# Feed-forward stages of a macaron layer: rows turned at an earlier tile, next gate ahead of the last down tiles, row adds on GpSimd

## The chip, the cores and the metric

One core of a Trainium2 chip runs the whole program. The metric is the device time of one execution in microseconds, the median of three runs of the kernel before; times and rows of the trace are those of one profiled execution.

## What is computed

A layer of the form feed-forward, attention, feed-forward on x of shape 4 x 512 x 256 in float32 (B, T, C in the kernel; B = 4 chunks of T = 512 rows).

```python
def ffn(x):                                   # HID = 704
    gate = silu(qlinear(x, wq_gate, s_gate))  # W = (wq - 128) * s, one scale for each output row
    up = qlinear(x, wq_up, s_up)
    return qlinear(gate * up, wq_down, s_down)
x = x + 0.5 * ffn(layernorm(x))
x = x + attention(layernorm(x))   # 16 heads of 16, 4 of keys/values, rope, causal
x = x + 0.5 * ffn(layernorm(x))
```

## The kernel before

All of x stays in SBUF as the tile X (16 tiles of 128 rows). Each engine has its own program, one after the other in order; the order of the work is written out by hand, and engines wait for each other through semaphores (h_done, hl_done, x_done and so on). A number in float32 is held as a high part and a low part (xh and xl, hh and hl, guh and gul, ...) so that products are exact enough; the high part is a copy on ScalarE, the low part a subtraction on VectorE or GpSimd. The low parts of the integer weights are zero here, and a branch leaves out their products: split3 (L422) then issues two matmuls for a product, and three for the projections.

**A feed-forward stage** goes over four chunks c of 512 rows (`stage` is 0 or 2; `n` is the running number, c or c + 4), and a chunk over HT = 6 tiles i of 128 hidden rows (the last has 64 for gate and 64 for up in one). For a tile:

- TensorE: gate(n, i) and up(n, i) into gu_bank (four PSUM banks, so two tiles), 4 matmuls of 512 columns each; L424 and L426 in the rows. gate waits for hf of tile i - 2.
- ScalarE: silu to sg (L1163), and, one tile later, the high part hh of hf (high_h, L1171).
- VectorE: hf = up * scale * silu(gate) (hidden, L864).
- GpSimd: hl, the low part of hf (low_h, L1392).
- TensorE: down(n, i), eight matmuls of 256 columns (L424 and L428 with dh in the rows), two tiles behind, into the two banks down_bank. It waits for hl.

After the last tile VectorE does add_down (L841): for each half p of the chunk it scales down_bank to `delta` (L850) and adds delta to the rows in X (L855), which raises x_done. down(n, 0) of the next chunk waits for x_done, as down_bank is then free. In the chunk before, TensorE issues down 4 at the chunk's end and down 5 behind gate/up 0 of the next chunk.

**The next chunk's rows** need: row statistics (L775, L782) and row sums (L788, L791) on VectorE, deviation on GpSimd (L1344 to L1347), normalize to xn on VectorE (L801), 8 transposes on TensorE (transpose_x, L461) into tr_bank, xh on ScalarE (L1089) and xl on VectorE (L807). Statistics and sums stand behind hidden(n, 1), xn behind hidden(n, 3), the transposes behind gate 5 (in front of down 3), xl behind hidden(n, 5). There is one pair xh, xl. Chunk B - 2 of the first stage has them one tile later each.

**First stage, first batch.** The attention's first batch is prepared in the first stage. Constants FIRST_... name for each step a place (chunk, tile): its statistics in chunk 1, its xn (into xa, which is ytok) at (2, 1), turned at (2, 3) into xah and xal (in qst), projections of keys and values at (2, 4), queries at (2, 5) and (3, 1), V at (3, 0). SyncE swaps halves of q_raw to q_swap by DMA (L347), GpSimd (keys and second half of the queries; L1374, L1376, L1379) and VectorE (first half of the queries; L872 to L877) rotate, ScalarE takes high and middle parts (L1109, L1113), GpSimd the remainder (rest_q, L1383) and the low part (low_q, L1387). SyncE then writes the parts to DRAM (L354) and reads them back expanded to kst (L359) and qst (L367); its queue takes these in the order swaps, keys written and read, queries 1 written and read, queries 2 written and read. The high and low parts of the projections' weights (split_projections, L1361) stand behind tile 3 of chunk 0.

**Attention** starts with scores (L618) and their maxima on VectorE (L975); the exponentials are on ScalarE (L1235). Its end (drain) already does most of chunk 0 of the second feed-forward, with rows of chunk 1 turned in it. Then chunks 1 to 3 of the second stage follow; on VectorE, ScalarE and GpSimd chunks 1 and 2 are a register loop (Fori). SyncE stores each chunk when x_done says so (L416).

## Time and profile before

| what | value |
|---|---|
| three runs, us | 401.44, 403.85, 404.28; median 403.85 |
| the profiled execution, us | 406.99, of them span 405.2 |
| mean granted clock of TensorE in it | 0.954 of full speed |
| TensorE busy | 350.5 us, 87% of the span, 2360 matmuls |
| VectorE busy | 277.6 us, 69% |
| GpSimd busy | 216.1 us, 53% |
| ScalarE busy | 214.0 us, 53% |

The first feed-forward runs from about 19 to 107 us of the span, the attention from there to about 320 (its drain, mixed with the second feed-forward, to 338), the second feed-forward to 398. In the rows PE is TensorE, DVE VectorE, ACT ScalarE, POOL GpSimd and SPq the DMA issues of SyncE; L with a number is the line in the kernel. Matmuls overlap, so the distance of two starts, not the duration shown, is what one costs in a row of them.

### The profile page before, as it was taken

What the parts mean: (1) busy time and instruction counts of PE and PEld (TensorE: products, weight loads), DVE (VectorE), ACT (ScalarE), POOL (GpSimd) and SP (SyncE); (2) the same over time, 40 slices, a digit from 0 to 9 for tenths busy, and PEclk for the clock granted to TensorE, in tenths of its full rate; (3) what the DMA queues carried; (4) which work ended last, traced back from release to release, by engine and by line L of the source; (5) the groups of instructions that cost most, each with busy time, mean ns of one, the idle gap of its engine ahead of it and who ended that gap; (6) DMA issues with size and microseconds to landing.
All of it is one profiled execution on the core that took longest, in us unless ns stands there. A gap on an engine that the chain in (4) does not pass through costs nothing.

```text
span 405.2 us, 6752 instructions
## 1 busy us (share of the span) xinstructions
PE 350.5 (87%) x2360; PEld 236.3 (58%) x2375; DVE 277.6 (69%) x570; ACT 214.0 (53%) x385; POOL 216.1 (53%) x252
## 2 busy tenths in 40 slices
PE   1787999999377777999889998999999999898991
PEld 1776878787244433554465544654464588676781
DVE  4864589868668775588767887788863355868632
ACT  2657244556212665676646776476656834343450
POOL 6128265568904689277792887822223333535451
PEclk9999899999769697999999999999999999999996
DMA  8900000013551435115342053411000000101011
GB/s 263 287 2 1 0 2 0 14 41 106 188 161 26 145 105 157 27 45 182 106 157 58 25 173 104 157 40 42 3 1 4 2 1 2 52 2 52 0 54 55
DMA packets 24307, 28.79 MB, mean 71 GB/s; under 512 B 5072, under 2 KB 20432, under 8 KB 24272
## 3 DMA queue, kind: packets, MB, share of 16 engines
q1 hardware_dynamic: 24272, 28.33, 23.2%
q8 instruction: 21, 0.34, 0.4%
q14 instruction: 14, 0.11, 0.1%
HBM read 13.44 MB, written 11.53 MB: 62 GB/s over the span
## 4 chain that ended last, share of the span: by engine, by line
PE 29%; POOL 20%; DVE 12%; issue 6%; ACT 6%; DMA 4%; SPq 3%; POOLq 0%; another core or an unknown queue 0%; DVEq 0%; ACTq 0%
PE bank L424 7%; PE bank L662 5%; POOL hl L1392 5%; PE bank L426 4%; DMA q_swap<-q_raw 4%; DVE mneg L975 4%; PE bank L647 3%; POOL parts L1374 3%; POOL q_swap L1376 3%; PE bank L428 3%; PE bank L618 3%; POOL xn L1355 3%; POOL q_swap L1379 3%; ACT pT L1235 3%; SPq L373 2%
## 5 line engine op out<-in xcount | busy, mean ns | idle before, releaser
L975 DVE TENSOR_REDUCE mneg<-bank 128x1 f32<-128x384 f32 (+3 forms) x176 | 106.7, 635 | 41.0 <-PE bank L623 38.1
L1235 ACT ACTIVATE pT<-bank 128x512 f32<-128x512 f32 x160 | 90.1, 594 | 43.0 <-PE bank L647 42.8
L1392 POOL TENSOR_TENSOR hl<-hf,hh 128x512 fp32r<-128x512 f32 (+1 forms) x48 | 64.7, 1350 | 76.0 <-ACT hh L1171 75.9
L618 PE MATMUL bank<-kst,qst 96*128 96x128 bf16 (+3 forms) x256 | 65.2, 313 | 11.1 <-DMA qst<-expand 7.1
L424 PE MATMUL bank<-xh,guh 128*128 128x512 f32 x176 | 71.6, 407 | 2.0 <-DVE hf L864 1.8
L1441 POOL TENSOR_SCALAR_AFFINE_SELECT pT<-pT 128x512 f32<-128x512 f32 x64 | 39.6, 635 | 56.0 <-ACT pT L1235 56.0
L426 PE MATMUL bank<-xl,guh 128*128 128x512 f32 x176 | 69.4, 394 | 0.0
L647 PE MATMUL bank<-qst,kst 99*128 99x512 bf16 (+3 forms) x256 | 62.0, 307 | 7.2 <-ACT pT L1235 3.6
L864 DVE SCALAR_TENSOR_TENSOR hf<-bank,s_gu,sg 128x512 f32<-128x512 f32 (+1 forms) x48 | 35.7, 746 | 37.4 <-ACT sg L1163 18.5
L424 PE MATMUL bank<-dh,hh 128*128 128x256 f32 (+1 forms) x192 | 51.5, 301 | 8.0 <-POOL hl L1392 7.7
L1171 ACT ACTIVATE hh<-hf 128x512 fp32r<-128x512 f32 (+1 forms) x48 | 30.1, 630 | 48.7 <-DVE hf L864 41.4
L618 PEld LDWEIGHTS bank<-kst,qst 96*128 96x128 bf16 x256 | 22.9, 100 | 53.3 <-DVE mneg L975 26.0
L428 PE MATMUL bank<-dh,hl 128*128 128x256 f32 (+1 forms) x192 | 48.4, 285 | 0.0
L662 PE MATMUL bank<-pT,vtok 128*32 128x128 f32 (+3 forms) x512 | 47.6, 449 | 0.0
L424 PEld LDWEIGHTS bank<-dh,hh 128*128 128x128 f32 (+1 forms) x192 | 36.9, 192 | 15.6 <-POOL hl L1392 12.8
L1163 ACT ACTIVATE sg<-bank,s_gu 128x512 f32<-128x512 f32 (+1 forms) x48 | 32.5, 680 | 23.3 <-PE bank L426 21.8
L424 PEld LDWEIGHTS bank<-xh,guh 128*128 128x128 f32 x176 | 33.5, 190 | 11.6 <-DVE hf L864 2.6
L623 PE MATMUL bank<-causal_b,ident_b 128*128 128x128 bf16 (+1 forms) x161 | 38.4, 239 | 0.0
L428 PEld LDWEIGHTS bank<-dh,hl 128*128 128x128 f32 (+1 forms) x192 | 37.1, 193 | 0.7
L426 PEld LDWEIGHTS bank<-xl,guh 128*128 128x128 f32 x176 | 33.4, 190 | 5.7
L647 PEld LDWEIGHTS bank<-qst,kst 99*128 99x128 bf16 x256 | 20.4, 99 | 22.9 <-ACT pT L1235 12.3
L1374 POOL TENSOR_TENSOR parts<-q_raw,cs 128x512 f32<-128x512 f32 x11 | 14.1, 1282 | 26.7 <-DVE mpart L991 17.3
(140 smaller groups left out, 528.2 us busy)
## 6 DMA issues: line engine op xcount, KB each, us to landing
qst<-expand SPq DMA_DIRECT2D x16, 384.0 KB, 4.0
expand<-parts SPq DMA_DIRECT2D x12, 384.0 KB, 3.0
q_swap<-q_raw SPq DMA_DIRECT2D x24, 128.0 KB, 2.4
expand<-parts SPq DMA_DIRECT2D x12, 256.0 KB, 3.2
out_dram<-X SPq DMA_DIRECT2D x4, 512.0 KB, 3.2
X<-L_attn_x_dram SPq DMA_DIRECT2D x1, 1536.0 KB, 9.3
...
```

What stands on the lines that cost most here:

```text
L424: pe.matmul(acc, ah, bh, start=start, stop=False, skip_group_check=check)
L426: last = pe.matmul(acc, ah, bl, start=False, stop=(stop and al is None), skip_group_check=check)
L428: last = pe.matmul(acc, al, bh, start=False, stop=stop, skip_group_check=check)
L618: pe.matmul(acc[:, keys * a:keys * a + keys], qst[0:QROWS, 4 * g + h, P * j:P * j + P], kst[0:QROWS, b % 2, g, 0:keys], start=(a == 0), st ...
L623: pe.matmul(diagonal, ident_b[:, :], causal_b[:, 0:n, :], start=False, stop=True, skip_group_check=True).then_inc(s_ready, 1)
L647: last = pe.matmul(p_bank[w % P_BANKS][:, col:col + n], kst[0:QROWS + PARTS, b % 2, g, P * kt:P * kt + P], qst[0:QROWS + PARTS, 4 * g + h, ...
L662: last = pe.matmul(pv_bank[VW * h:VW * h + VW, P * kt:T], vtok[:, kt, g, :], pT[:, g % 2, u, col:col + T - P * kt], start=(kt == 0), stop= ...
L864: dve.scalar_tensor_tensor(hf[0:rows, i % 2, :], gu_bank[u][0:rows, :], s_gu[0:rows, s:s + 1], sg[0:rows, i % 2, :], ALU.mult, ALU.mult).t ...
L975: dve.tensor_reduce(mneg[:, g % 2, heads[0]:heads[-1] + 1, j], acc[:, 0:keys * len(heads)].rearrange("p (a k) -> p a k", k=keys), AX.X, AL ...
L1235: act.activation(pT[:, g % 2, i, :], p_bank[w % P_BANKS][:, :], ACT.Exp, scale=float(HD) ** -0.5).then_inc(exp_done, 1)
L1392: pool.tensor_tensor(hl[0:rows, i, :], hf[0:rows, i % 2, :], hh[0:rows, i, :].bitcast(F32), ALU.subtract).then_inc(hl_done, 1)
L1441: pool.affine_select(out=view, in_=view, compare_op=ALU.is_ge, fill=0.0, base=0, pattern=[[0, count], [1, P]], channel_multiplier=-1).then ...
```

## The change

- Adds: VectorE keeps the scaling to delta; there are two delta buffers (the second lies in pT, called raw). GpSimd adds both halves to X, in its queue behind low_h of tile 0 of the next chunk, and raises x_done; after the last chunk it adds the first half, and VectorE the second. down(n, 0) waits for delta_done in place of x_done. The last store is split in two halves of a chunk.
- Order on TensorE: down 4 and down 5 of a chunk both stand behind gate/up 0 of the next one. The rows are turned at tile 4 (in front of down 2 in the second stage and chunk 1 of the first, behind it in chunks 0 and 2). In the last chunk down 2 stands behind gate 5.
- Two pairs of turned rows: even n use xh, xl; odd n use xah, xal.
- VectorE: xn behind hidden(n, 2); xl behind hidden(n, 4); statistics of the chunk after the next one behind hidden 3, its sums behind hidden 4 (behind hidden 4 and 5 in chunk 0 of the first stage).
- ScalarE: high_x at tile 4; high_h waits for the matching down tile of the chunk before, where it waited for all of them.
- First batch: statistics at (1, 2), sums at (1, 3), xn at (1, 5), turned at (2, 0), projections at (2, 1), (2, 2), (2, 3), V at (3, 5); the steps behind them follow. The splits of the projections are spread over tiles. SyncE waits for the last hf of the stage before it reads queries 2.
- xn of the attention's first chunk of turned rows (n = B + 1) moves from the attention into the first stage, at (3, 5); statistics and sums of chunk 2 of the second stage move into the drain.
- The register loops of chunks 1 and 2 are written out.

The diff, cut to its core:

```diff
-FIRST_X_AT = (2, 3)
-FIRST_PROJECT_AT = [(2, 4), (2, 5), (3, 1)]
-FIRST_V_AT = (3, 0)
-FIRST_HIGH_AT = [(3, 0), (3, 2)]
-FIRST_MIDDLE_AT = [(3, 1), (3, 3)]
-FIRST_KV_AT = [(2, 4), (2, 5), (2, 5), (3, 0), (3, 1)]
-FIRST_Q_AT = [(3, 1), (3, 1), (3, 1), (3, 2), (3, 3)]
-SECOND_NORMALIZE_AT = [(0, 0), (0, 1)]
+FIRST_X_AT = (2, 0)
+FIRST_PROJECT_AT = [(2, 1), (2, 2), (2, 3)]
+FIRST_V_AT = (3, 5)
+FIRST_HIGH_AT = [(2, 4), (3, 0)]
+FIRST_MIDDLE_AT = [(3, 0), (3, 2)]
+FIRST_KV_AT = [(2, 2), (2, 2), (2, 2), (2, 4), (3, 0)]
+FIRST_Q_AT = [(2, 5), (2, 5), (2, 5), (3, 1), (3, 2)]
+PROJECTIONS_ACT_AT = [(0, 3), (0, 4), (1, 1)]
+PROJECTIONS_POOL_AT = [(1, 1), (1, 2), (1, 5)]
...
-        delta = sb("delta", [P, 2, C])
+        delta = [sb("delta", [P, 2, C]), raw[:, 0:2 * C].rearrange("p (a c) -> p a c", a=2)]
...
+        def x_parts(n):
+
+            return (xh, xl) if n % 2 == 0 else (xah, xal)
...
+            sp.wait_ge(h_done, PRIMED + HT * B)
...
+            for c in range(B - 1):
                 sp.wait_ge(x_done, PRIMED + 2 * B * X_PER_CHUNK + X_PER_CHUNK * (c + 1))
-                sp.dma_start(out_rows[:, tiles(c, 0, NT), :], X[:, tiles(c, 0, NT), :]).then_inc(stored, 16)
-            sp.wait_ge(stored, 16 * B)
+                store(c * NT, NT)
+            sp.wait_ge(x_done, PRIMED + (3 * B - 1) * X_PER_CHUNK + 1)
+            store((B - 1) * NT, 2)
+            sp.wait_ge(last_half, 1)
+            store((B - 1) * NT + 2, 2)
+            sp.wait_ge(stored, 16 * (B + 1))
...
-                    if added is not None and t % 2 == 0 and not (isinstance(added, int) and added == PRIMED):
-                        pe.wait_ge(x_done, added - X_PER_CHUNK + t // 2 + 1)
+                    if kt == 0 and t % 2 == 0 and n % B > 0:
+                        pe.wait_ge(delta_done, 2 * (n - 1) + t // 2 + 1)
...
                 if at == FIRST_PROJECT_AT[2]:
-                    project_qkv(0, 2, tr_bank[1])
+                    pe.wait_ge(raw_done[0], 1)
+                    project_qkv(0, 2, tr_bank[0])
...
-                late = stage == 0 and c == B - 2
+                early = stage > 0 or c == 1
...
-                    if i == 0 and not (isinstance(c, int) and c == 0):
-                        down(n - 1, HT - 1, low)
-                    if i == 2 and isinstance(n, int) and n == 0:
+                    if i == 0 and c > 0:
+                        for kt in range(HT - (1 if stage and c == 1 else 2), HT):
+                            down(n - 1, kt, low)
...
-                    if stage == 0 and (i < 3 or i == HT - 1):
+                    if stage == 0 and i < 3:
                         first_batch((c, i))
-                    if i == HT - 1 and following is not None and not late:
+                    if i == 4 and following is not None and early:
                         transpose_x(order(stage, c + 1))
-                    if i >= 2:
-                        down(n, i - 2, low, PRIMED + X_PER_CHUNK * (c + stage * B) if i == 2 else None)
-                    if stage == 0 and 3 <= i < HT - 1:
+                    if i == HT - 1 and following is None:
+                        down(n, 2, low)
+                    if i >= 2 and not (i == 4 and following is None):
+                        down(n, i - 2, low)
+                    if stage == 0 and i >= 3:
                         first_batch((c, i))
-                    if i == HT - 1 and late:
+                    if i == 4 and following is not None and not early:
                         transpose_x(order(stage, c + 1))
-                    if i == HT - 1:
-                        down(n, HT - 2, low)
+                if following is None:
+                    down(n, HT - 2, low)
...
-                done = PRIMED + X_PER_CHUNK * stage * B + p
+                done = PRIMED + X_PER_CHUNK * stage * B
                 if p == 0:
                     dve.wait_ge(down_done, PRIMED + HT * n + HT)
                 dve.wait_ge(x_done, X_PER_CHUNK * c + done)
-                dve.tensor_tensor(delta[:, :, :], down_bank[p][:, :].rearrange("p (a c) -> p a c", a=2),
+                dve.tensor_tensor(delta[p][:, :, :], down_bank[p][:, :].rearrange("p (a c) -> p a c", a=2),
                                   sd_half[:, :].rearrange("p (a c) -> p a c", a=1).to_broadcast([P, 2, C]),
                                   ALU.mult).then_inc(delta_done, 1)
-                dve.wait_ge(delta_done, 2 * n + p + 1)
-                rows = X[:, tiles(c, 2 * p, 2), :]
-                dve.tensor_tensor(rows, rows, delta[:, :, :], ALU.add).then_inc(x_done, 1)
+                if n == 2 * B - 1 and p == 1:
+                    dve.wait_ge(delta_done, 2 * n + p + 1)
+                    rows = X[:, tiles(c, 2 * p, 2), :]
+                    dve.tensor_tensor(rows, rows, delta[p][:, :, :], ALU.add).then_inc(last_half, 1)
...
                 def first_batch(c, i):
-                    if c == 1 and i in (2, 4):
-                        for t in (i - 2, i - 1):
-                            tile_stats(0, t)
-                    if (c, i) == (1, 4):
-                        aggregate(FIRST)
-                    if (c, i) == (2, 1):
+                    if (c, i) == (1, 2):
+                        dve.wait_ge(x_done, PRIMED + X_PER_CHUNK)
+                        row_stats(FIRST, 0)
+                    if (c, i) == (1, 3):
+                        row_sums(FIRST, 0)
+                    if (c, i) == (1, 5):
                         for t in range(NT):
                             normalize_tile(FIRST, 0, t, xa)
-                    if (c, i) == FIRST_X_AT:
-                        low_x(FIRST, xah, xal)
+                    if (c, i) == (2, 1):
+                        row_stats(order(0, B - 1), B - 1)
+                        row_sums(order(0, B - 1), B - 1)
                     for step, at in enumerate(FIRST_Q_AT):
                         if (c, i) == at:
                             first_q(step)
-                    if (c, i) == (3, 4):
+                    if (c, i) == (3, 3):
                         row_stats(B + 1, 1)
+                        row_sums(B + 1, 1)
                     if (c, i) == (3, 5):
-                        row_sums(B + 1, 1)
+                        normalize(B + 1, 1)
...
+                    ahead = (stage == 0 and c == 0) or (stage > 0 and c < B - 2)
                     hidden(n, 0)
-                    if before:
-                        for p in range(2):
-                            add_down(stage, c - 1, p)
+                    for p in range(2 if c > 0 else 0):
+                        add_down(stage, c - 1, p)
+                        if p == 0 and stage == 0 and (c, 0) == FIRST_X_AT:
+                            low_x(FIRST, xah, xal)
                     hidden(n, 1)
...
-                    if following is not None and not late:
                         row_stats(nx, following)
                         row_sums(nx, following)
...
                     hidden(n, 2)
-                    if late:
-                        row_stats(nx, following)
-                        row_sums(nx, following)
+                    if following is not None and not first:
+                        normalize(nx, following)
                     if stage == 0:
                         first_batch(c, 2)
                     hidden(n, 3)
-                    if following is not None and not late:
+                    if first:
                         normalize(nx, following)
+                    elif ahead:
+                        row_stats(nx + 1, c + 2)
                     if stage == 0:
                         first_batch(c, 3)
                     hidden(n, 4)
-                    if late:
-                        normalize(nx, following)
+                    if following is not None:
+                        low_x(nx, *x_parts(n + 1))
+                    if first:
+                        row_stats(nx + 1, c + 2)
+                    elif ahead:
+                        row_sums(nx + 1, c + 2)
                     if stage == 0:
                         first_batch(c, 4)
                     hidden(n, 5)
-                    if following is not None:
-                        low_x(nx)
-                    if stage == 0 and c == 1:
-                        row_sums(FIRST, 0)
+                    if first:
+                        row_sums(nx + 1, c + 2)
...
-                        if b == 0 and (slot, i) in SECOND_NORMALIZE_AT:
-                            for t in range(2):
-                                normalize_tile(B + 1, 1, 2 * i + t)
...
             def high_h(n, i):
                 rows = P if i < FULL else REST
                 act.wait_ge(h_done, PRIMED + HT * n + i + 1)
-                if i == 0:
+                if n == B and i == 0:
                     act.wait_ge(down_done, PRIMED + HT * n)
+                elif n > 0 and n != B:
+                    act.wait_ge(down_done, PRIMED + HT * (n - 1) + i + 1)
                 act.activation(hh[0:rows, i, :], hf[0:rows, i % 2, :], ACT.Copy).then_inc(hh_done, 1)
...
-                        if first and i == 3:
-                            split_projections()
+                        if i == 4 and following is not None:
+                            high_x(order(stage, c + 1), x_parts(n + 1)[0])
+                        if stage == 0 and (c, i) in PROJECTIONS_ACT_AT:
+                            split_projections(PROJECTIONS_ACT_AT.index((c, i)))
                         if stage == 0:
                             first_batch((c, i))
-                    if following is not None:
-                        high_x(order(stage, c + 1))
                     high_h(n, HT - 1)
...
+                def add_rows(c, p):
+                    n = c + base
+                    pool.wait_ge(delta_done, 2 * n + p + 1)
+                    rows = X[:, tiles(c, 2 * p, 2), :]
+                    pool.tensor_tensor(rows, rows, delta[p][:, :, :], ALU.add).then_inc(x_done, 1)
+
+                deviations = {(0, 1): 1, (0, 5): 2, (1, 4): FIRST, (2, 1): B, (3, 4): B + 1} if stage == 0 else {(1, 5): 2 * B + 3}
+
+                def chunk(c):
                     for i in range(HT):
                         low_h(c + base, i)
-                        if first and i == 3:
-                            split_projections()
-                        if i == (3 if late else 1) and following is not None:
-                            deviation(order(stage, c + 1))
+                        if i == 0 and c > 0:
+                            for p in range(2):
+                                add_rows(c - 1, p)
+                        if stage == 0 and (c, i) in PROJECTIONS_POOL_AT:
+                            split_projections(PROJECTIONS_POOL_AT.index((c, i)))
+                        if (c, i) in deviations:
+                            deviation(deviations[(c, i)])
                         if stage == 0:
                             first_batch((c, i))
...
+                for c in range(1 if stage else 0, B):
+                    chunk(c)
+                for p in range(1 if stage else 2):
+                    add_rows(B - 1, p)
...
+                    if i == 0:
+                        deviation(2 * B + 2)
```

## Rows read from the trace of the kernel before

**Rows 1.** Stretches; the columns are in the first line
```profile
core 0: us, PE busy (x) PEld busy (x) DVE busy (x) ACT busy (x) POOL busy (x), PEclk, DMA share, GB/s
338.00:358.29 20.29, 18.58 (x103) 14.73 (x101) 14.36 (x26) 8.65 (x14) 8.36 (x9) 1.00 0.08 27
83.82:106.70 22.88, 20.66 (x110) 16.77 (x110) 15.84 (x26) 11.72 (x20) 20.19 (x18) 0.97 0.31 100
106.70:122.20 15.50, 8.03 (x36) 5.18 (x37) 10.61 (x17) 2.32 (x5) 3.85 (x4) 0.61 0.52 153
```

**Rows 2.** TensorE in order of time, second feed-forward (start us, us, what)
```profile
350.11 0.50 PE L424 MATMUL bank<-xh,guh 128*128 128x512 f32 x1 [0.81 <-DVE hf L864]
...
354.56 1.09 PE L461 MATMUL bank<-ident,xn 128*128 128x128 f32 x8 [0.26 <-DVE xn L801]
...
355.41 0.36 PE L424 MATMUL bank<-dh,hh 128*128 128x256 f32 x1
...
357.23 0.39 PE L424 MATMUL bank<-dh,hh 128*128 128x256 f32 x1 [0.64 <-POOL hl L1392]
...
386.42 0.39 PE L424 MATMUL bank<-xh,guh 128*128 128x512 f32 x1
...
388.26 0.28 PE L424 MATMUL bank<-dh,hh 128*128 128x256 f32 x1
...
389.20 0.39 PE L424 MATMUL bank<-xh,guh 128*128 128x512 f32 x1
...
396.61 0.38 PE L424 MATMUL bank<-dh,hh 64*128 64x256 f32 x1 [1.28 <-POOL hl L1392]
```

**Rows 3.** VectorE in order of time, second feed-forward
```profile
345.90 1.39 DVE L775 BATCH_NORM_STATS2 stats<-X 128x6 f32 x4
...
349.30 0.75 DVE L864 SCALAR_TENSOR_TENSOR hf<-bank,s_gu,sg 128x512 f32<-128x512 f32 x1
...
352.15 2.35 DVE L801 TENSOR_SCALAR xn<-X,mean,rstd 128x256 f32 x4
...
357.24 1.27 DVE L807 TENSOR_TENSOR xl<-bank,xh 128x512 fp32r<-128x512 f32 x2
...
362.45 1.63 DVE L855 TENSOR_TENSOR X<-X,delta 128x512 f32 x1 [0.16 <-DVE delta L850]
...
397.84 0.69 DVE L850 TENSOR_TENSOR delta<-bank,sd_half 128x512 f32<-128x512 f32 x1 [3.27 <-PE bank L428]
```

**Rows 4.** GpSimd in order of time, second feed-forward
```profile
346.73 1.30 POOL L1392 TENSOR_TENSOR hl<-hf,hh 128x512 fp32r<-128x512 f32 x1 [3.53 <-ACT hh L1171]
...
362.24 1.29 POOL L1392 TENSOR_TENSOR hl<-hf,hh 128x512 fp32r<-128x512 f32 x1 [2.58 <-ACT hh L1171]
```

**Rows 5.** ScalarE in order of time, second feed-forward, last chunk
```profile
392.08 0.63 ACT L1171 ACTIVATE hh<-hf 128x512 fp32r<-128x512 f32 x1 [1.06 <-DVE hf L864]
...
393.10 0.69 ACT L1163 ACTIVATE sg<-bank,s_gu 64x512 f32<-64x512 f32 x1 [0.39 <-PE bank L426]
```

**Rows 6.** SyncE's DMA issues in order of time
```profile
79.30 13.37 SPq L347 DMA_DIRECT2D q_swap<-q_raw  x6
...
97.10 1.57 SPq L354 DMA_DIRECT2D expand<-parts  x3
...
400.92 0.38 SPq L416 DMA_DIRECT2D out_dram<-X  x1
```

**Rows 7.** GpSimd in order of time, first feed-forward
```profile
35.58 2.39 POOL L1361 TENSOR_TENSOR w3l<-pT,w3h 128x384 fp32r<-128x384 f32 x2
...
83.18 1.29 POOL L1374 TENSOR_TENSOR parts<-q_raw,cs 128x512 f32<-128x512 f32 x1 [1.85 <-DMA q_swap<-q_raw]
...
95.47 1.61 POOL L1387 TENSOR_TENSOR parts<-q_swap,parts 128x512 bf16<-128x512 f32 x1
```

**Rows 8.** TensorE in order of time, first feed-forward and start of the attention
```profile
40.47 0.57 PE L424 MATMUL bank<-dh,hh 128*128 128x256 f32 x1 [2.37 <-POOL hl L1392]
...
112.18 0.58 PE L618 MATMUL bank<-kst,qst 96*128 96x128 bf16 x4 [5.33 <-DMA qst<-expand]
```

86 lines of the change are left out of this document (38 added, 48 removed).

## The prediction

> **What bounds the kernel now.** I read the page first (shares of busy time, the 40 slices, the chain that ended last), then the stretches, then TensorE's waits and the order of time on each engine. The page names TensorE as the busiest engine, but the average hides three kinds of stage. In the two feed-forward stages TensorE is nearly always busy, while the start of the attention is a hole.
>
> [Rows 1] are the stretches. In the second feed-forward the first of two like chunks takes 20.29 us (the other's row repeats it). What is TensorE's own work in a chunk? [Rows 2] show tile 3 of the last chunk without any wait: gate and up (8 matmuls) take 388.26 - 386.42 = 1.84 us, a down tile (8 matmuls) 389.20 - 388.26 = 0.94. The turning of rows (8 transposes) takes 355.41 - 354.56 = 0.85. A chunk has five full gate/up pairs, one lone gate (half a pair), six down tiles and one turning: 9.2 + 0.92 + 5.64 + 0.85 = 16.6 us. So 3.7 us of each such chunk are waits and small gaps. [Rows 2] name the large ones: 0.81 for hf, 0.26 for xn, 0.64 for hl, in that order. The same rows show the end: the last down tile waits 1.28 us for hl.
>
> [Rows 3] tell why hf is late. VectorE does four row statistics from 345.90, then aggregates and sums, and only at 349.30 the next hf: 3.4 us of statistics stand in front of a tile that TensorE waits for. xn of the next chunk then takes 2.35 us from 352.15, in front of hf of tile 4. The statistics, in turn, could start only after VectorE's own adds to the rows. [Rows 4]: GpSimd is idle 3.53 us in front of hl of tile 1 there, for want of hh.
>
> In the first feed-forward the last stretch is different: GpSimd is busy 20.19 of 22.88 us [rows 1]. Then TensorE has 8.03 us of work in 15.5 us, at a granted clock of 0.61 (between the two levels, 1.2 and 2.4 GHz): it waits for the first batch's keys and queries.
>
> **The change, part by part.** *Second feed-forward.* The statistics are taken one chunk ahead and stand behind hf of tile 3, the sums behind hf of tile 4; the rows are turned at tile 4, one tile earlier; the down tiles 4 and 5 of a chunk stand behind the next chunk's gate/up 0; VectorE keeps the two scalings (0.69 each, [rows 3]), and the two adds go to GpSimd. I walk one chunk from the start of gate/up 0 at 0, in this order: gate/up 0 to 1.84, down 4 and 5 of the chunk before to 3.7, gate/up 1 to 5.5, gate/up 2 to 7.4, down 0 to 8.3, gate/up 3 to 10.2, down 1 to 11.1, gate/up 4 to 13.0, turning to 13.8, down 2 to 14.8, gate 5 to 15.7, down 3 to 16.6. VectorE: scaling at 3.8 to 5.2, hf1 at 5.6, hf2 at 7.5, xn 8.2 to 10.6 (at the 2.35 of [rows 3]), hf3 to 11.3, statistics to 13.2 (of the 3.4 above some 1.9, the sums have the rest), hf4 to 14.0, xl (1.27, [rows 3]) to about 15.5 with its wait for xh, sums to 16.9, hf5 to 17.6. xn is ready 2.4 us before the turning, xl 1.1 before the next gate, hf3 long before gate 5. Only hl5 (hf5, then hh at 0.63 [rows 5] and hl at 1.29 [rows 4], with their hand-overs: 19.7) is a little late for down 5, which stands at 16.6 + 1.84 + 0.94 = 19.4: 0.3 us. I leave 0.5 of the 3.7 us as waits and gaps. Two chunks: -6.4. Bounds: -7.4 (all gaps go) to -1.6 (only the 0.81 at hf goes, in either chunk).
>
> GpSimd gets two adds of about 1.29 us in each chunk, the time of its other two-input instruction of that shape [rows 4]. They are queued between hl0 and hl1. Before, 3.53 us were idle there; the adds take 2.6. hl1 is wanted only behind gate/up 3. I cost them at nothing; without that cover it is 2.6 us a chunk.
>
> *Last chunk.* down 2 now stands behind gate 5, so three down tiles and not two cover the chain silu, hf, hh, hl of tile 5. That would be 0.94 us. But hf4 is no earlier, and ScalarE does hh4 before silu5, which sat idle only 0.39 for its gate [rows 5]: -0.4.  Bounds -0.9 to 0.
>
> *End.* From the first scaling to the store's issue it is 400.92 - 397.84 = 3.1 us [rows 3, 6]. Four VectorE instructions become two, then its second add, with GpSimd's first add beside them: 0.69 + 1.29 + some 0.35 for the first half's issue gives about 2.5 to the second issue, and each store is half as large: -0.6. Bounds -1.2 to +0.3 (one more DMA issue of 0.38).
>
> *First feed-forward and the start of the attention.* What ends the hole is a chain [rows 6 to 8]: keys copied (79.30: swap issued), GpSimd's rotation from 83.18, the keys' low part at 95.47 to 97.1, its write issued at 97.10, then keys and queries written and read back, first scores at 112.18. From write to scores: 15.1 us, all SyncE and DMA, and nothing of that is changed. So the question is when the key's low part ends. I walk the new order with the durations above. Chunk 0: the splits of the projections (2.39 for two of the three, [rows 7]) leave GpSimd's queue in front of hl4, so TensorE's 2.37 us [rows 8] go, and with them the half clock behind them: that row's matmul takes 0.57 against 0.39 at [rows 2]. Against that, statistics of chunk 2 stand in front of hf5 of chunk 0: about 1.5 us of wait at down 5. Gate/up 1 of chunk 1 starts near 43.2. At the end of chunk 1 I find another 0.9 us (GpSimd does the deviation of the first batch in front of hl5; VectorE waits for it with that batch's xn), so the first batch's turning is at 60.6 and the key projection at 63.3 to 64.7. With the 3.9 us of swap (83.18 - 79.30) the data are there at 69.3. GpSimd comes to the rotation at 71 behind hl2 (the sums of chunk 3 are in VectorE's queue in front of hf2) and ends it at 75. The remainder stands at tile 4 and ends near 81.4, since ScalarE reaches the high part only behind its turned rows. The low part stands at tile 0 of chunk 3, behind hl0 and both adds of chunk 2; VectorE's three rotation steps of the queries put hf0 at 83.5: hl0 to 85.6, adds to 88.2, low part to 89.9. That is 7.2 us before 97.1. The scores start near 105.0. TensorE's last down tile is at 102 by the same walk, so it is in time. I take -7.2. Bounds: -10 (the last down tile, not the keys, decides: 102.1 for 112.18) and -2 (GpSimd's eight adds, 10.3 us in this stage, eat most of it).
>
> Not in the sum: after the hole the attention is not changed, except that four xn and the statistics of one chunk change places: VectorE is shorter at the start by 1.4 us and longer in the drain by 3.4, where it sat idle at that time. I take 0, bounds -2.5 (clock, below) to +2. Loops written out in place of registers: 0, since the first stage had them written out already; bounds -0.3 to +0.5.
>
> The sum: -6.4 - 0.4 - 0.6 - 7.2 = -14.6; I give back 0.3 for waits of a semaphore at each new hand-over: -14.3. The profiled execution's own time is 406.99 (span 405.2 and 1.8 around it), which gives 392.7. The median of the three runs, 403.85, is 3.1 below it; from there, 389.6.
>
> **What else could go wrong with the adds.** In [rows 3 and 4] VectorE's add at 362.45, beside GpSimd's hl at 362.24, takes 1.63 us, while the scaling of the same size, from PSUM, takes 0.69: two instructions that read SBUF get in each other's way. The adds leave VectorE, where this is paid now, but each of GpSimd's 15 adds can hold up VectorE's xn in turn. At 1.29 us (one GpSimd instruction) for each of the six turnings with adds near them that is 7.7 us. I have paid for some of it with xn at 2.35 us, so it stands as rival 4. The Trainium skill, page "SBUF — State Buffer", section "SBUF: two separate sides", has it as a rule: VectorE with two SBUF inputs or in a two-port mode and GpSimd take one pair of ports for a whole instruction, and the other blocks. By it the result would be rival 4's.
>
> **Rivals.** (1) *GpSimd becomes the bound of the first stage.* For: 20.19 of 22.88 busy before any add [rows 1]. Against: its queue had holes in the chunk before. Then the keys are 3 us and not 7.2 earlier: 389.6 + 4.2 = 393.8. (2) *The attention starts warm.* TensorE's idle time ahead of the first scores (5.33 us, [rows 8]) shrinks to 3 and the granted clock of 0.61 rises; of TensorE's 8.03 us there some 2.5 go: 387.1. (3) *The attention takes the gain back*: the scores are sooner, but the next batch's keys are held by something whose time did not move. Only the second feed-forward and the end count: 389.6 + 7.2 = 396.8. (4) *GpSimd's adds block VectorE's xn*: 397.3, from the 7.7 above. For: 1.63 against 0.69. Against: xn stands 2.4 us ahead of the turning. (5) *Slower: the adds set TensorE's pace.* The two adds stand in front of hl1, and if hl1 comes after gate/up 3, TensorE waits for down 1. By the walk above the second add ends at 6.5 and hl1 at 8.3, and down 1 stands at 10.2: it decides once 1.9 us of delay have gathered in GpSimd's queue. Six chunks have adds in them, at 2.6 us and 0.5 of blocking each: 389.6 + 18.6 = 408.2. Against: the 3.53 us of idle time that the adds fill [rows 4]. (6) *The change does little*: the waits turn into others of the same size, 402 to 406.
>
> **How the numbers follow.** Forecast 0.49, (1) 0.21, (2) 0.10, (3) 0.05, (4) 0.05, (5) 0.05, (6) 0.05. The forecast and (1) to (4) are faster by over 1% (about what a measurement of this kernel tells from no change): 0.90; (6) is within 1%: 0.05; (5) is slower: 0.05. The time is the forecast's, 389.6. The range goes from 384.5 (keys at their bound of -10, and most of the clock's gain) to 397.5 (rivals 3 and 4); left out are (5), (6) and a tail at either end.
>
> **What would show it.** Right: chunks of the second stage at about 17.1 us; no wait of TensorE for hf or xn there; first scores at about 105; GpSimd's adds at 1.3 us; stores issued 2.5 us after the first scaling. Wrong: TensorE waits for hl1 or for xl at gate 0; keys' low part after 94; a wait in the attention that is longer than before. The forecast falls if the first scores do not move, or the chunks stay near 20.

## The result and the profile after

The changed kernel takes 400.9 us (median of 22 runs, 397.95 to 403.97) where the kernel before takes 405.43 in the same comparison (22 runs); the ratio is 0.9902, 95% interval 0.9879 to 0.9925. That is a gain of 4.5 us where 14.3 were forecast: the sign was right, the time of 389.6 was not, and 400.9 lies above the range. The profiled execution has a span of 399.8 us, where the one before has 405.2. In all that follows a time is the median of all executions of a kernel, while a ratio leaves out those executions of either kernel that were over 1.5% above its fastest, so the two do not always divide out.

**Second feed-forward.** VectorE's first scaling of each chunk marks the pace (start us, us, engine, line, what):

```profile
342.40 0.69 DVE L869 TENSOR_TENSOR delta<-bank,sd_half 128x512 f32<-128x512 f32 x1 [0.31 <-PE bank L440]
...
359.76 0.69 DVE L869 TENSOR_TENSOR delta<-bank,sd_half 128x512 f32<-128x512 f32 x1 [1.14 <-PE bank L440]
...
376.75 0.69 DVE L869 TENSOR_TENSOR delta<-bank,sd_half 128x512 f32<-128x512 f32 x1 [1.21 <-PE bank L440]
...
392.41 0.69 DVE L869 TENSOR_TENSOR delta<-bank,sd_half 128x512 f32<-128x512 f32 x1 [3.30 <-PE bank L440]
```

The steps are 17.36, 16.99 and 15.66 us; before they were 20.35, 20.20 and 16.04. From the first to the last it is 50.0 us, before 56.6 (it ended at the 397.84 of [rows 3]). TensorE's waits between them, listed by what it waited for (us in total, times, longest), hold one line:

```profile
PE bank L436 <- POOL hl L1416: 1.4, 3, 0.9
```

The waits for hf and xn of [rows 2] are gone.

**The end.** VectorE, GpSimd and SyncE in order of time:

```profile
393.02 0.68 DVE L869 TENSOR_TENSOR pT<-bank,sd_half 128x512 f32<-128x512 f32 x1
393.73 1.26 DVE L875 TENSOR_TENSOR X<-X,pT 128x512 f32<-128x512 f32 x1
```
```profile
393.18 1.26 POOL L1437 TENSOR_TENSOR X<-X,delta 128x512 f32<-128x512 f32 x1 [2.07 <-DVE delta L869]
```
```profile
394.47 0.92 SPq L420 DMA_DIRECT2D out_dram<-X  x2
```

The two adds lie side by side, and VectorE's takes 1.26 us. The two issues end at 395.39, so the second begins near 395.0, 2.6 us behind the last chunk's first scaling; the one of [rows 6] came 3.1 behind. To the end of the span it is 399.8 - 392.41 = 7.4 us all the same, as before (405.2 - 397.84).

**First feed-forward and start of the attention.** TensorE, against [rows 8]:

```profile
42.32 0.38 PE L436 MATMUL bank<-dh,hh 64*128 64x256 f32 x1 [1.42 <-POOL hl L1416]
...
65.05 1.97 PE L473 MATMUL bank<-ident,ytok 128*128 128x128 f32 x8 [0.96 <-DVE ytok L820]
...
69.28 0.39 PE L436 MATMUL bank<-qst,w3h 128*128 128x512 f32 x1
...
109.97 0.58 PE L436 MATMUL bank<-dh,hh 64*128 64x256 f32 x1 [2.71 <-POOL hl L1416]
...
111.97 0.61 PE L636 MATMUL bank<-kst,qst 96*128 96x128 bf16 x4
```

The first batch's rows are turned at 65.05 (before 72.47) and the first key projection runs at 69.28 (before 77.01), but the first scores stand at 111.97, where [rows 8] have 112.18. Of 7.7 us won at the projection 0.2 are left at the scores. The keys' low part of [rows 7] begins at 94.36, for 95.47, and SyncE issues the keys' write here, for 97.10 in [rows 6]:

```profile
95.56 1.57 SPq L359 DMA_DIRECT2D expand<-parts  x3
```

So the keys are written 1.5 us sooner, where 7.2 were forecast. Why the projection is no earlier than 69.28 shows on VectorE and GpSimd:

```profile
49.74 3.89 DVE L820 TENSOR_SCALAR xn<-X,mean,rstd 128x256 f32<-128x256 f32 x4
53.56 1.40 DVE L793 BATCH_NORM_STATS2 stats<-X 128x6 f32<-128x256 f32 x4
55.08 0.38 DVE L800 BATCH_NORM_AGGREGATE mv<-stats 128x2 f32<-128x6 f32 x4
55.38 0.72 DVE L885 SCALAR_TENSOR_TENSOR hf<-bank,s_gu,sg 128x512 f32<-128x512 f32 x1
```
```profile
49.41 1.22 POOL L1385 TENSOR_TENSOR w3l<-pT,w3h 128x384 fp32r<-128x384 f32 x1
50.59 1.35 POOL L1416 TENSOR_TENSOR hl<-hf,hh 128x512 fp32r<-128x512 f32 x1
51.90 1.26 POOL L1385 TENSOR_TENSOR w3l<-pT,w3h 128x384 fp32r<-128x384 f32 x1
56.84 1.27 POOL L1416 TENSOR_TENSOR hl<-hf,hh 128x512 fp32r<-128x512 f32 x1 [3.68 <-ACT hh L1195]
```

Beside three GpSimd instructions in a row, xn takes 3.89 us. The statistics stand behind it, and the next hf behind them, at 55.38; GpSimd then sits idle 3.68 us for it. Around the first scores, GpSimd's queue runs like this, with ScalarE behind it:

```profile
112.84 1.27 POOL L1437 TENSOR_TENSOR X<-X,delta 128x512 f32<-128x512 f32 x1 [1.57 <-DVE delta L869]
114.06 1.27 POOL L1437 TENSOR_TENSOR X<-X,pT 128x512 f32<-128x512 f32 x1
115.29 1.16 POOL L1407 TENSOR_TENSOR q_swap<-q_swap,parts 128x512 f32<-128x512 f32 x1
117.19 1.16 POOL L1411 TENSOR_TENSOR parts<-q_swap,parts 128x512 bf16<-128x512 f32 x1 [0.74 <-ACT parts L1133]
```
```profile
116.48 0.63 ACT L1133 ACTIVATE parts<-q_swap 128x512 bf16<-128x512 f32 x1 [4.55 <-POOL q_swap L1407]
117.02 1.07 ACT L1266 ACTIVATE xh<-bank 128x512 fp32r<-128x512 f32 x2
```

The last two adds stand in the queue first and wait for their scaling, and the queries' remainder, whose last operand ScalarE has made by 111.93, waits behind them. ScalarE waits 4.55 us for it, and the second batch's xh stands behind ScalarE. The first exponential starts at 136.77 (before 134.29): from the first scores 24.8 us, before 22.1.

### The profile page after: what moved, and what is told of

It reads as the page before. It is cut to its first block, busy times and chain, and to the rows that moved or that the text cites. A ratio compares the mean times of both kernels' runs of the same rounds, so it can differ in the third digit from the quotient of the medians.

```text
span 399.8 us, 6671 instructions
## 1 busy us (share of the span) xinstructions
PE 349.7 (87%) x2375; PEld 240.1 (60%) x2375; DVE 272.2 (68%) x555; ACT 214.2 (54%) x385; POOL 233.7 (58%) x267
## 4 chain that ended last, share of the span: by engine, by line
PE 39%; POOL 18%; DVE 7%; ACT 7%; DMA 6%; issue 5%; SPq 4%; POOLq 0%; DVEq 0%; ACTq 0%
PE bank L436 12%; PE bank L438 8%; PE bank L680 5%; DMA q_swap<-q_raw 5%; PE bank L440 4%; POOL hl L1416 3%; PE bank L665 3%; POOL parts L1398 3%; ACT pT L1259 3%; POOL q_swap L1400 3%; SPq L378 3%; PE bank L636 3%; POOL q_swap L1403 3%; DVE mneg L996 3%; POOL xn L1379 2%
## 5 line engine op out<-in xcount | busy, mean ns | idle before, releaser
L1259 ACT ACTIVATE pT<-bank 128x512 f32<-128x512 f32 x160 | 89.9, 595 | 43.0 <-PE bank L665 42.8
L1416 POOL TENSOR_TENSOR hl<-hf,hh 128x512 fp32r<-128x512 f32 (+1 forms) x48 | 63.1, 1316 | 64.5 <-ACT hh L1195 64.3
L636 PE MATMUL bank<-kst,qst 96*128 96x128 bf16 (+3 forms) x256 | 66.1, 319 | 7.7 <-DMA qst<-expand 3.1
L436 PE MATMUL bank<-dh,hh 128*128 128x256 f32 (+1 forms) x192 | 49.1, 290 | 10.5 <-POOL hl L1416 10.5
L440 PE MATMUL bank<-dh,hl 128*128 128x256 f32 (+1 forms) x192 | 47.3, 281 | 0.0
L641 PE MATMUL bank<-causal_b,ident_b 128*128 128x128 bf16 (+2 forms) x176 | 45.1, 256 | 0.0
L436 PE MATMUL bank<-qst,guh 128*128 128x512 f32 x88 | 36.9, 420 | 0.0
L438 PE MATMUL bank<-qst,guh 128*128 128x512 f32 x88 | 36.4, 414 | 0.0
L436 PE MATMUL bank<-xh,guh 128*128 128x512 f32 x88 | 36.2, 411 | 0.0
L438 PE MATMUL bank<-xl,guh 128*128 128x512 f32 x88 | 34.8, 395 | 0.0
L665 PEld LDWEIGHTS bank<-qst,kst 99*128 99x128 bf16 x256 | 20.0, 98 | 23.4 <-ACT pT L1259 13.2
L820 DVE TENSOR_SCALAR xn<-X,mean,rstd 128x256 f32<-128x256 f32 x32 | 23.0, 780 | 5.4 <-POOL rstd L1371 5.4
```

The costliest lines, as they stand in the source:

```text
L436: pe.matmul(acc, ah, bh, start=start, stop=False, skip_group_check=check)
L438: last = pe.matmul(acc, ah, bl, start=False, stop=(stop and al is None), skip_group_check=check)
L440: last = pe.matmul(acc, al, bh, start=False, stop=stop, skip_group_check=check)
L636: pe.matmul(acc[:, keys * a:keys * a + keys], qst[0:QROWS, 4 * g + h, P * j:P * j + P], kst[0:QROWS, b % 2, g, 0:keys], start=(a == 0), st ...
L641: pe.matmul(diagonal, ident_b[:, :], causal_b[:, 0:n, :], start=False, stop=True, skip_group_check=True).then_inc(s_ready, 1)
L665: last = pe.matmul(p_bank[w % P_BANKS][:, col:col + n], kst[0:QROWS + PARTS, b % 2, g, P * kt:P * kt + P], qst[0:QROWS + PARTS, 4 * g + h, ...
```

## The experiments

Each ratio is to the kernel before in the same comparison, with its 95% interval. The profiled executions of one kernel differ by some 3 us in the first stage (last experiment), so a profile tells here what waits for what, and the medians tell what it is worth.

**1. The remainder in front of the last adds.**

```diff
+                if stage == 0:
+                    rest_q(0, 2)
+                    low_q(0, 2)
                 for p in range(1 if stage else 2):
                     add_rows(B - 1, p)
...
-                rest_q(0, 2)
-                low_q(0, 2)
```

> The kernel after, with one edit: at the end of the first feed-forward GpSimd does the remainder and low part of the second half of the queries (115.29 to 118.35 in the profile after) in front of the two adds of the last chunk (112.84 to 115.33), not behind them. Theory: these adds hold ScalarE, which waits for the remainder in front of the turned rows of the attention's second batch, so the key projection of that batch (120.11) comes 2.0 to 2.5 us sooner and the whole kernel is 2 to 2.5 us shorter than the kernel after, near 398.5. Rival: the start of the attention is paced by the half clock and by VectorE's maxima; then the projection moves but the end does not, and the time stays within 0.5 us of the kernel after.

Measured: 398.55 us (4 runs), ratio 0.9873 (0.9799 to 0.9947). GpSimd in order of time:

```profile
109.44 1.16 POOL L1407 TENSOR_TENSOR q_swap<-q_swap,parts 128x512 f32<-128x512 f32 x1 [0.74 <-ACT parts L1129]
111.33 1.16 POOL L1411 TENSOR_TENSOR parts<-q_swap,parts 128x512 bf16<-128x512 f32 x1 [0.74 <-ACT parts L1133]
112.45 1.27 POOL L1437 TENSOR_TENSOR X<-X,delta 128x512 f32<-128x512 f32 x1
```

From the first scores (109.39) to the first exponential (130.82) it is now 21.4 us for 24.8. But the changed kernel's second profile (experiment 12) has 23.2, so 1.6 of these 3.4 us are no effect of the queue's order; 1.8 are left for it. The way was not the one expected either: the second batch's key projection comes 6.58 us behind the first scores here, and 6.65 in experiment 12, so it is not sooner; what is sooner is shown there. The time of 398.55 lies at the 398.5 expected, but the ratio's interval overlaps the changed kernel's, so what the order is worth is not settled by this run alone.

**2. and 3. The adds back on VectorE, in one stage each.** In the first feed-forward (2, shown), or in the second (3, with stage > 0 in the condition); GpSimd's adds are left out there:

```diff
+                if stage == 0 and not (n == 2 * B - 1 and p == 1):
+                    dve.wait_ge(delta_done, 2 * n + p + 1)
+                    rows = X[:, tiles(c, 2 * p, 2), :]
+                    dve.tensor_tensor(rows, rows, delta[p][:, :, :], ALU.add).then_inc(x_done, 1)
```

> The kernel after, with all row adds of the first feed-forward on VectorE again (second feed-forward as it is). Theory (GpSimd's adds cost the first stage): xn of the four chunks, which takes 3.9, 3.4, 4.3 and 4.3 us in the profile after, goes back to near 2.4, the keys' low part (95.5 us) comes 2 to 3 us sooner, and the attention starts without the 2.5 us of adds ahead of the queries' remainder: 3 to 5 us shorter than the kernel after. Rival: xn is held by the low parts hl, not by the adds, and VectorE gets 0.7 to 1.6 us per add more to do: same or up to 2 us longer.

> The kernel after, with all row adds of the second feed-forward on VectorE again. Theory (the order of the tiles gave the 6.7 us that the second stage won, the adds on GpSimd next to nothing): the stretch from gate/up 0 of chunk 1 to the last scaling (52.0 us after, 59.7 before) stays within 1 us, and the time too. Rival (TensorE no longer waits for the adds, which is what won it): the stretch goes up by 1.4 us or more for each of the three chunks, 3 to 5 us in all.

Measured (2): 402.89 us (10 runs), ratio 0.9977 (0.9939 to 1.0015), slower than the changed kernel's 0.9902. xn still took 4.26, 3.34, 5.34 and 4.29 us: the adds are not what stretches it. That theory fell; the other work that GpSimd does at that time is enough. The adds on GpSimd are worth some 2 to 3 us in this stage (0.9977 - 0.9902 of 405; 0.9977 - 0.9929 against experiment 12, whose interval overlaps this one). Measured (3): 402.17 us (10 runs), ratio 0.993 (0.9887 to 0.9974), which overlaps the changed kernel's. From the first to the last chunk's scaling it is 52.4 us, 2.4 more than with the adds on GpSimd: between the theory (within 1) and the rival (3 to 5). VectorE there:

```profile
360.76 1.19 DVE L875 TENSOR_TENSOR X<-X,delta 128x512 f32<-128x512 f32 x1
...
362.59 0.69 DVE L875 TENSOR_TENSOR X<-X,pT 128x512 f32<-128x512 f32 x1
```

So of the 6.6 us of the second stage 2.4 come from the place of the adds, and the other 4.2 from the rest of the change there (statistics, turning, down tiles, second pair of turned rows), which no run takes apart.

**4. and 5. The second batch's statistics, deviation and turning at their old places**, alone (4), and together with experiment 1 (5):

```diff
-                    if (c, i) == (3, 3):
-                        row_stats(B + 1, 1)
-                        row_sums(B + 1, 1)
-                    if (c, i) == (3, 5):
-                        normalize(B + 1, 1)
+                    if (c, i) == (3, 4):
+                        row_stats(B + 1, 1)
+                    if (c, i) == (3, 5):
+                        row_sums(B + 1, 1)
...
                     for slot, i in STEPS:
+                        if b == 0 and (slot, i) in [(0, 0), (0, 1)]:
+                            for t in range(2):
+                                normalize_tile(B + 1, 1, 2 * i + t)
```

(GpSimd's deviation moves too: behind the stage's last low part in 4, and behind the queries' remainder and low part in 5)

> The kernel after, with the statistics, sums and deviation of the attention's second batch back at the end of chunk 3 and its xn back in the attention. Theory: they delay hf4 and hf5 of the last chunk (statistics in front of hf4, deviation in front of hl5) and the 4.3 us of xn delay the last scaling; without them TensorE's wait of 2.71 us at the last down tile falls below 1.5, but the queries land at about 110.0 anyway, so the first scores move by at most 1.5 us and the total by 0 to 1.5 us. Rival: the place of these steps is what ate the whole gain: 3 us or more shorter than the kernel after.

> The kernel after with both edits of e1 and e4: the low part of the second half of the queries in front of the last adds, and the steps of the attention's second batch back behind the stage. Theory: the two act on different waits (ScalarE's wait in front of the turned rows; hl5 and xn at the end of the last chunk), but the first scores are tied to the queries' landing, so first scores to first exponential is 21 to 22 us as in e1 and the total gains 0 to 1 us on e1. Rival: they remove the same wait; the profile is that of e1. Second rival: with xn of the second batch in the attention again, first scores to exponential goes back to 23.5 as in e4.

Measured (4): 400.71 us (10 runs), ratio 0.9889 (0.9843 to 0.9935): no difference from the changed kernel that can be told. The 2.71 us of wait at the last down tile fall to 1.76, and the first scores then wait for the queries' transfer instead (3.77 us). Measured (5): 402.05 us (4 runs), ratio 0.9889 (0.9808 to 0.9969), inconclusive: the interval holds experiment 1's value and the changed kernel's.

**6. The splits of the projections one chunk earlier**, with experiment 1:

```diff
-        PROJECTIONS_POOL_AT = [(1, 1), (1, 2), (1, 5)]
+        PROJECTIONS_POOL_AT = [(0, 3), (0, 4), (1, 5)]
```

> The kernel of e1, with GpSimd's two splits of the qkv weights at tiles 3 and 4 of chunk 0 in place of tiles 1 and 2 of chunk 1. Theory (unbroken GpSimd work beside xn is what stretches it, not the row adds): xn at about 48 us falls from 4.2 to 3.0 us or less, hf3 behind it comes 1.2 us sooner, and the first batch's rows are turned 0.5 to 1.2 us sooner counted from the first xn (31.2 us in e1). Rival: the splits in chunk 0 delay hl5 there by as much, and nothing moves or TensorE's wait at the last down tile of chunk 0 grows.

Measured: 395.59 us (4 runs, 394.33 to 396.83), ratio 0.9747 (0.967 to 0.9824), the fastest of all. VectorE at the place of the 3.89 us shown above:

```profile
50.09 2.35 DVE L820 TENSOR_SCALAR xn<-X,mean,rstd 128x256 f32<-128x256 f32 x4
```

One GpSimd instruction (50.91, 1.37 us) lies beside it now and not three. The first batch's rows are turned at 63.85. In the profile after, which like this one runs below full clock from 45 to 50 us (0.73 there, 0.79 here), it is 65.05, 1.2 us later; in experiment 1's, at 1.00 in that stretch, it is 63.68. So the 0.5 to 1.2 us of the theory show only against the profile with the like clock. TensorE's waits for hl from 34 to 120 us sum to 7.7 us, where experiment 1 has 9.1. All this is less than the medians differ by (3 us to experiment 1, with intervals that overlap); the rest isn't located, since one profile stands for each kernel.

**7. The first batch's statistics one tile later**, with experiment 1:

```diff
-                    if (c, i) == (1, 2):
+                    if (c, i) == (1, 3):
                         dve.wait_ge(x_done, PRIMED + X_PER_CHUNK)
                         row_stats(FIRST, 0)
```

(the sums and GpSimd's deviation move by a tile as well)

> The kernel of e1, with the statistics of the attention's first batch behind hf3 of chunk 1 and its sums behind xl, one tile later each (deviation one tile later as well). Theory: the 1.8 us of statistics no longer stand in front of hf3, so TensorE's wait of 0.8 us at down 3 of chunk 1 goes; but the deviation comes later, so the first batch's xn does as well, and the turning of its rows moves by less than 0.5 us. Rival: the statistics in front of hf3 set the pace of the chunk, and the turning comes 1 to 2 us sooner.

Measured: 400.25 us (4 runs), ratio 0.9883 (0.9806 to 0.9961), no gain over experiment 1. VectorE:

```profile
63.57 1.38 DVE L820 TENSOR_SCALAR ytok<-X,mean,rstd 128x256 f32<-128x256 f32 x4 [4.68 <-POOL rstd L1371]
```

The deviation now ends behind hl5 and a split, VectorE waits 4.68 us for it, and TensorE 2.87 for the rows. These four tiles show something else as well: GpSimd is idle beside them, and they take 1.38 us.

**8. and 10. The kernel before, with the change in the second feed-forward and at the end alone**, in two comparisons. The first feed-forward has the old order and VectorE's adds:

```diff
-                    with dve.Fori(1, B - 1) as c:
-                        chunk(c, c + 1)
...
+                    for c in range(1, B):
+                        chunk2(c, c + 1 if c < B - 1 else None)
```

(and chunk2, add_down2 and the order of TensorE, ScalarE and GpSimd as in the change, for this stage only)

> The kernel before, with the change made in the second feed-forward (and the drain ahead of it) alone: order of the tiles, adds on GpSimd, two pairs of turned rows, split store; first feed-forward and attention as before. Theory (the second stage gives its whole gain, the first stage takes some of it back): 6.6 us shorter than before, near 399, and first to last scaling 50.0 us against 56.6; 1.5 to 2.5 us shorter than the kernel after. Rival: the gain in the second stage depends on what the first leaves behind; 2 to 4 us shorter than before.

> The kernel before with the change in the second feed-forward and the end alone, measured again beside the changed kernel itself. Theory (in the first stage the whole change gives nothing or takes back a little): 0 to 1.5 us faster than the changed kernel in the same comparison, so a ratio to before near 0.984; first exponential 134.3 to 134.8, chunk scalings 50.0 us from first to last. Rival (the first stage's part of the change gives something after all, and the earlier single result was noise): 1 to 2 us slower than the changed kernel.

Measured (8): 399.39 us (4 runs), ratio 0.9771 (0.9674 to 0.9869). Measured (10): 399.39 us (6 runs), ratio 0.9835 (0.9779 to 0.9891). From the first to the last chunk's scaling it is 50.0 us in both. By experiment 10 the second stage alone gives 6.7 us (0.0165 of 405.75, interval 4.4 to 9.0), more than the whole change.

**9. Early splits, experiment 1, and the second batch's turning at its old place** (the edits of 6 and 5 together, so that GpSimd's deviation stands behind the queries' remainder and low part):

> The splits of the projections in chunk 0, the queries' remainder ahead of the last adds, and the second batch's turning back at its old place. Theory (the early turning of the second batch puts four steps in front of the last down tile's operands and is worth about a microsecond if it goes): first scores near 108 us, 1 us below the kernel with early splits and early remainder alone (395.6), so 394.5. Rival (the queries set the first scores once the last down tile is free, so nothing is gained there, and the turning costs VectorE time in the drain instead): first exponential no earlier than 131 and the time at 396 to 398.

Measured: 402.15 us (12 runs), ratio 0.992 (0.9888 to 0.9951). The theory fell, and the time is worse than the rival's too. TensorE, GpSimd, VectorE and ScalarE in order of time:

```profile
105.70 0.58 PE L636 MATMUL bank<-kst,qst 96*128 96x128 bf16 x4 [0.17 <-issue]
...
118.94 0.47 PE L436 MATMUL bank<-xh,w3h 128*128 128x512 f32 x1 [0.91 <-DVE xl L1028]
```
```profile
109.24 1.02 POOL L1373 TENSOR_TENSOR rstd<-veps,neg_half 128x4 f32<-128x4 f32 x1
```
```profile
110.29 2.62 DVE L820 TENSOR_SCALAR xn<-X,mean,rstd 128x256 f32<-128x256 f32 x2 [3.44 <-POOL rstd L1373]
```
```profile
132.84 0.60 ACT L1261 ACTIVATE pT<-bank 128x512 f32<-128x512 f32 x1 [0.74 <-PE bank L665]
```

The first scores are at 105.70, the time that the prediction gave them, and it helps nothing: the second batch's key projection comes 13.2 us behind them, where experiment 6 has 6.6 (110.50 and 117.06), and the first exponential is 1.9 us later than there (130.95). Part of that is the edit's own: VectorE's xn of the second batch waits 3.44 us for the deviation, which this edit puts behind two more steps of GpSimd's queue. The first scores are no measure of the stage. The second batch's keys are: in all fourteen profiles the first exponential comes 8.36 to 8.43 us behind the start of GpSimd's rotation of these keys (here 124.41 and 132.84).

**11. Both last adds on VectorE**, each behind its scaling, on the kernel of experiment 6:

```diff
-                if n == 2 * B - 1 and p == 1:
+                if n == 2 * B - 1:
...
-                for p in range(1 if stage else 2):
+                for p in range(0 if stage else 2):
```

> Early splits and early remainder, and both last adds to the rows done by VectorE, each behind its own scaling, instead of one by GpSimd and one by VectorE. Theory (at the end the two adds, on two engines, hold each other up: each takes 1.26 us where VectorE alone took 0.69): the adds take 0.69 each, the second ends 2.7 us behind the start of the last chunk's first scaling instead of 2.6, so nothing is lost by taking GpSimd out, and the time stays at 395.6. Rival (the split over two engines does help): the end is 0.6 us longer.

Measured: 396.56 us (6 runs, 394.88 to 400.39), ratio 0.9782 (0.974 to 0.9824), as in experiment 6 within the intervals (GpSimd then adds nothing at the end). VectorE and SyncE:

```profile
392.07 0.69 DVE L869 TENSOR_TENSOR delta<-bank,sd_half 128x512 f32<-128x512 f32 x1 [3.30 <-PE bank L440]
392.79 0.69 DVE L875 TENSOR_TENSOR X<-X,delta 128x512 f32<-128x512 f32 x1
393.40 0.68 DVE L869 TENSOR_TENSOR pT<-bank,sd_half 128x512 f32<-128x512 f32 x1
394.12 0.69 DVE L875 TENSOR_TENSOR X<-X,pT 128x512 f32<-128x512 f32 x1
```
```profile
393.51 1.70 SPq L420 DMA_DIRECT2D out_dram<-X  x2
```

Each add takes 0.69 us, the last ends at 394.81, 2.74 us behind the first scaling (2.58 in the profile after), and the span ends 398.5 - 392.07 = 6.4 us behind it. The profiles with the changed kernel's end have from 6.2 (experiment 7) to 7.4 (the profile after). So two engines win 0.16 us at the last add, and that is lost in the scatter of what follows.

**12. The changed kernel again**, beside 9, 10 and 11:

> The changed kernel as it is, as the bar for the three others on the same chip. Every theory expects about 401 us, a ratio to before near 0.99, first scores at 112 us and 50.0 us from the first to the last chunk's scaling.

Measured: 401.76 us (12 runs), ratio 0.9929 (0.9891 to 0.9967), 2.4 us above experiment 10 in the same comparison; the two intervals meet at 0.9891. Its profile has a span of 396.3 us, with the key projection at 66.43 and the first scores at 108.87, three microseconds before those of the first profile of the very same kernel. The stretches of TensorE (span and us, busy, granted clock, DMA share, GB/s), first of the profile above, then of this one:

```profile
65.00:70.00 5.00, 4.95 (x20) 0.69 0.00 0
...
91.00:96.00 5.00, 5.00 (x16) 0.66 0.00 0
```
```profile
65.00:70.00 5.00, 5.00 (x23) 1.00 0.03 7
...
91.00:96.00 5.00, 4.92 (x29) 1.00 0.34 117
```

The program is the same, and so are the waits in front of these stretches (0.96 us at 65.05 for 0.95 at 63.65, 2.56 at 89.90 for 2.59 at 87.22), but once a part of them ran at half the clock, 1.2 for 2.4 GHz, and once none did. The old first stage scatters in the same way. Experiment 10 has it, and TensorE there waits as long as in the 40.47 of [rows 8], but the matmul behind the wait takes 0.39 us and not 0.57, and its granted clock from 40 to 45 us is 1.00 for 0.66:

```profile
40.15 0.39 PE L433 MATMUL bank<-dh,hh 128*128 128x256 f32 x1 [2.40 <-POOL hl L1462]
```

So the like pair for the first stage is experiments 10 (old) and 12 (new), both at full clock up to 100 us: keys written at 94.96 and 93.38, first scores at 109.50 and 108.87, first exponential at 132.18 and 132.07, span 396.2 and 396.3. The keys are 1.6 us sooner, and at the first exponential 0.1 is left. What lies between, in experiment 12, ScalarE with SyncE below:

```profile
127.51 0.63 ACT L1129 ACTIVATE parts<-q_swap 128x512 bf16<-128x512 f32 x1 [5.55 <-POOL q_swap L1403]
128.05 0.25 ACT L1251 ACTIVATE mT<-bank 48x128 bf16<-48x128 f32 x1
...
132.07 0.60 ACT L1259 ACTIVATE pT<-bank 128x512 f32<-128x512 f32 x1 [0.74 <-PE bank L665]
```
```profile
117.55 0.79 SPq L372 DMA_DIRECT2D qst<-expand  x2
118.39 1.10 SPq L352 DMA_DIRECT2D q_swap<-q_raw  x2
```

The copy of the first batch's maxima (mT) stands in ScalarE's queue behind the high part of the second batch's keys, and that waits for GpSimd's rotation, which waits for the swap. The swap stands in SyncE's queue behind the reading of the last queries, and the queries' low part, behind GpSimd's last adds, sets when these are read. From the swap's issue to the rotation it is 5.26 us here, with 0.05 us between the end of the last read's issue and the swap's; with 0.72 between them it is 4.67 (profile after), with 1.17 it is 4.13 (experiment 1), with 2.25 it is 3.17 (experiment 6), with 7.1 it is 3.43 (profile before). That the two transfers slow each other when they are close would fit; no run tests it alone. Of the 1.8 us between this profile and experiment 1's the shorter swap is 1.1, and its issue, 0.6 us sooner behind the scores, the rest.

## Why the prediction missed

**The second feed-forward: right.** Forecast 6.4 for two chunks and 0.4 for the last; measured 3.0 + 3.2 and 0.4 in the steps between scalings (20.35 to 17.36, 20.20 to 16.99, 16.04 to 15.66). The chunk of 17.1 by the walk took 17.0 and 17.4. TensorE's waits left for hl are 1.4 us in all, where the walk had 0.3 a chunk. The adds fit in GpSimd's idle time, as forecast; put back on VectorE they cost 2.4 us (experiment 3). Experiment 10 gives this half and the end 6.7 us, for 7.4 forecast, and experiment 8 agrees within its wide interval.

**The end: the issue right, the gain not seen.** The second issue was put 2.5 us behind the first scaling and came 2.6 behind it, although VectorE's add took 1.26 us beside GpSimd's and not the 0.69 that it takes alone (experiment 11). From the first scaling to the span's end the profile after has 7.4 us, as before, and the others with the same end have 6.2 to 7.4: the 0.6 forecast cannot be told from that scatter.

**The first feed-forward and the start of the attention: this term failed, and it holds nearly all of the error.** It stood at -7.2. The whole change gains 4.5 us, the second stage alone 6.7 by its ratio; in one comparison the changed kernel takes 401.76 and the second stage alone 399.39, so the first stage's part of the change takes back 2.4 instead of giving 7.2. That it gives nothing like 7.2 is shown; that it takes something back is likely, as the two intervals only meet, but the like pair of profiles does not show where. The step that failed is the walk to the end of the keys' low part: 89.9 forecast, 7.2 before the old 97.1, and 95.5 measured (93.4 in experiment 12, for 95.0 in 10). Where the walk left the profile:
- *xn at 2.35 us.* That was the duration of xn in the order before. In the new order GpSimd works without a break there (splits, hl, rotation), and xn takes 3.89, 3.35, 4.31 and 4.30 us in the profile after. Gate/up 1 of chunk 1 starts at 43.4, for 43.2 by the walk. hf3 of that chunk, behind xn and the statistics, would be near 51.9 if the walk is carried on from there, and is at 55.38 (53.98 in experiment 12, without the half clock); the rows are turned at 65.05 (63.65), for 60.6, and the key projection is at 69.28 (66.43), for 63.3. With the splits away from it that xn takes 2.35, and the rows are turned 1.2 us sooner than in the profile with the like clock (experiment 6).
- *The last chunk's tail.* "TensorE's last down tile is in time" was wrong: hl5 stands behind the second batch's deviation and a step of the rotation, and the tile waits 2.71 us at 109.97. But with that wait down to 1.76 the queries' transfer ends last (experiment 4), so it alone was worth nothing that could be told.
- *The last adds.* The prediction counted GpSimd's eight adds as work and gave them idle time. It did not ask what stood behind the last two in the queue: the queries' remainder and low part, the last queries' transfer behind these, and the swap of the second batch's keys behind that. Experiment 1 took them out of the way, and the stretch from scores to first exponential is 21.4 us there, for 24.8 and 23.2 in the two profiles of the changed kernel.
- *"Not in the sum: the attention 0, bounds -2.5 to +2."* From the first scores to the first exponential the profile after has 2.7 us more than the one before; the like pair has 0.5 more (23.2 for 22.7). The last adds are in both; the rest of the 2.7 goes with the clock of the one execution.

**The rivals.** Rival 4 (GpSimd's adds block VectorE's xn) named the mechanism but blamed the wrong instructions: with the adds on VectorE, xn takes as long (experiment 2). What it says of the two engines is borne out by rows: four tiles of xn take 1.38 us with GpSimd idle and up to 5.36 beside a full GpSimd queue, each tile of some 0.35 us held up for about one GpSimd instruction of 1.3. The Trainium skill, page "SBUF — State Buffer", section "SBUF: two separate sides", says that a VectorE instruction with two SBUF inputs or in a two-port mode and a GpSimd instruction exclude each other, and that the one that starts first holds the shared ports to its end. The last add, with two inputs in SBUF, agrees (1.26 us for 0.69). xn has one, so it falls under the rule only if it runs in such a mode, which no trace here names; its 1.38 to 5.36 us are as they would be then. Rival 3 (the attention takes the gain back) gave 396.8; its mechanism is what experiment 9 shows, with first scores at 105.70 and no gain behind them, but in the changed kernel its gain was never there to take. Rival 1 (GpSimd as the bound of the first stage) is half right: the engine isn't full, but its order sets the two delays. Rival 2 (a warm start) did not happen: TensorE no longer waits at the scores for the queries, yet from 106.70 to 122.20 the granted clock is 0.69 for 0.61, and the stretch behind the scores is not shorter. Rival 5 did not happen; what rival 6 says, waits that turn into others of the same size, holds of the first stage alone.

**Two smaller ones.** The median of before was taken as 403.85, from three runs; with 22 it is 405.43. Of the gain 9.8 us are missing (14.3 for 4.5), while 400.9 is 11.3 above 389.6, and the other 1.6 are this shift of the base. And the half clock that was to go with the 2.37 us of wait in chunk 0 was a matter of chance before as well: the profile before has it and experiment 10's, with 2.40 us of wait at the same place, has not; the profile after has it and experiment 12's has not. So that gain was not the change's to give.

**Still open.** Why experiment 6 is 5 to 6 us faster than the changed kernel, when its profile shows waits for hl shorter by some 1.1 us than experiment 12's and a first exponential no earlier than experiment 1's. The mean granted clock of its four executions (0.960) is higher than that of experiment 12's twelve (0.950), and among the executions of one kernel (those with six and more) a clock higher by 0.01 goes with 1 to 4 us less, so fewer stretches at half clock would fit; in which stretches that is, one profile cannot show. Experiment 11, the same but for its end, repeats the gain (396.56), with 0.9575.
